# State-space layer on one core: order of the C spread, of one decay pair behind the Silu, and which even product is GpSimd's

## The diff under test

GpSimd's even product is number 12 of sixteen, no longer 10. On TensorE the spread of C for unit u + 2 stands ahead of the sum of unit u, but for those units with side transposes that have no job; before it stood behind the sum, but for units that had both. At a unit whose product is GpSimd's, TensorE now does the odd sum and the side transposes first and the fill after them. On ScalarE the decays of unit 44 are issued at 40, right behind the Silus, no longer at 42.

```diff
-    C_EVEN = (10,)
+    C_EVEN = (12,)
...
                     for u in range(0, UN, 2):
-                        if turned(u + 3) and u + 3 < UN:
-                            fill(u + 3, b)
-                        elif u + 3 > UN and not last:
-                            fill(u + 3 - UN, b + 1)
-                        if u:
-                            total(u - 1, b)
-                        elif not (isinstance(b, int) and b == 0):
-                            total(UN - 1, b - 1)
-                        if not c_pool(u):
+                        c = SIDE.get(u)
+
+                        def fill_next():
+                            if u + 3 > UN:
+                                if not last:
+                                    fill(u + 3 - UN, b + 1)
+                            elif turned(u + 3):
+                                fill(u + 3, b)
+
+                        def total_odd():
+                            if u:
+                                total(u - 1, b)
+                            elif not (isinstance(b, int) and b == 0):
+                                total(UN - 1, b - 1)
+
+                        def spread_next():
+                            if ph.has(c):
+                                pe.wait_ge(s_ce, (at(ph, c[0]) * 4 + c[1]) * 3 + (c[2] + 1))
+                            if u + 2 < UN and not c_pool(u + 2):
+                                spread_c(ph, u + 2)
+                            elif u + 2 == UN and not last:
+                                spread_c(ph, 0)
+                        if c_pool(u):
+                            total_odd()
+                            if ph.has(c):
+                                side(c[1], c[2], at(ph, c[0]))
+                            fill_next()
+                        else:
+                            fill_next()
+                            total_odd()
                             pe.wait_ge(s_hc, b * NCD + (c_dve_of(u) + 1))
-                        c = SIDE.get(u)
-                        if ph.has(c):
-                            side(c[1], c[2], at(ph, c[0]))
+                            if ph.has(c):
+                                side(c[1], c[2], at(ph, c[0]))
                         job_of(ph, u)
-                        early = ph.has(c) and u in JOBS
-                        if not early:
+                        if ph.has(c) and u not in JOBS:
                             total(u, b)
-                        if ph.has(c):
-                            pe.wait_ge(s_ce, (at(ph, c[0]) * 4 + c[1]) * 3 + (c[2] + 1))
-                        if u + 2 < UN and not c_pool(u + 2):
-                            spread_c(ph, u + 2)
-                        elif u + 2 == UN and not last:
-                            spread_c(ph, 0)
-                        if early:
+                            spread_next()
+                        else:
+                            spread_next()
                             total(u, b)
                         job_of(ph, u + 1)
...
                         if u + 2 < UN:
-                            decay(ph, u + 2, b)
+                            if u != SILU_AT + 2:
+                                decay(ph, u + 2, b)
...
                         if u == SILU_AT:
                             silus(ph, not last, True, b)
+                            decay(ph, u + 4, b)
```

## The computation

```python
def step(h, inp):
    u, dt, Bl, Cl = inp
    dA = jnp.exp(dt[..., None] * A)
    h = h * dA + (dt * u)[..., None] * Bl[:, :, None, :]
    y = jnp.einsum('bkdn,bkn->bkd', h, Cl)
    return (h, y)
...
_, ys = lax.scan(step, h0, (us, dt_t, B_t, C_t))
out_y = ys.transpose(1, 2, 3, 0) + Dsr[None, :, :, None] * xs
...
y = (y - mu) / jnp.sqrt(var + 1e-05) * ln_w + ln_b
y = y * jax.nn.silu(z)
return y @ out_proj_w.T
```

## Baseline

| | before |
| --- | --- |
| median of 3 runs | 27016.82 us |
| profiled execution | 27017.94 us, span 27016.1 us |
| granted TensorE clock, mean | 0.958 |
| TensorE busy | 21747.3 us (80%) |
| VectorE busy | 24925.4 us (92%) |
| ScalarE busy | 23842.3 us (88%) |
| GpSimd busy | 23352.2 us (86%) |
| from 5000 to 10000 us: VectorE, ScalarE, GpSimd, TensorE busy | 4753.41, 4523.14, 4771.47, 4063.69 us |

### Profiler output for the unedited kernel

One profiled execution on the slowest core, in us unless ns is written; L12 is line 12 of the kernel. 1 busy time (PEld: TensorE's weight loads), 2 busy tenths in 40 slices (PEclk: granted clock), 3 DMA queues, 4 the chain that ended last, 5 costly groups with the idle time before them and its releaser, 6 DMA issues.

```text
span 27016.1 us, 494797 instructions
## 1 busy us (share of the span) xinstructions
PE 21747.3 (80%) x144686; PEld 16542.5 (61%) x144686; DVE 24925.4 (92%) x23231; ACT 23842.3 (88%) x49162; POOL 23352.2 (86%) x10372
## 2 busy tenths in 40 slices
PE   5997688888888888888888888888888888888887
PEld 1775466666666666666666666666666666666666
DVE  6776799999999999999999999999999999999999
ACT  5886789999998999989899998999999999999998
POOL 4000799999999999999999999999999999999999
PEclk8998899999999999999999999999999999999999
DMA  4113333333333333333333333333333333333333
GB/s 159 53 53 116 113 109 106 107 109 106 107 107 108 106 109 107 105 109 107 107 107 108 107 107 108 107 107 108 107 108 108 107 109 106 108 108 107 107 110 96
DMA packets 2188707, 2865.47 MB, mean 106 GB/s; under 512 B 695003, under 2 KB 964859, under 8 KB 2177787
## 3 DMA queue, kind: packets, MB, share of 16 engines
q1 hardware_dynamic: 2181978, 2803.33, 33.8%
q10 hardware_dynamic: 4608, 33.82, 0.3%
HBM read 2667.01 MB, written 169.74 MB: 105 GB/s over the span
## 4 chain that ended last, share of the span: by engine, by line
ACT 34%; PE 24%; issue 16%; DVE 11%; POOL 3%; ACTq 1%; DVEq 0%; POOLq 0%
DVE hst L1593 10%; ACT dAs L1460 9%; PE yps L1298 8%; ACT dbT L1482 8%; ACT dA L1460 6%; PE dbx L1283 5%; PE misc L1199 5%; PE misc L1218 2%; ACT vab L1415 2%; POOL hc L1670 1%; PE misc L1235 1%; DVE hc L1601 1%; ACT dbx L1460 1%; POOL dbu L1656 1%; PE cps L1260 1%
## 5 line engine op out<-in xcount | busy, mean ns | idle before, releaser
L1656 POOL TENSOR_TENSOR dbu<-dtu,bb 128x1024 f32<-128x1024 f32 x4096 | 9707.4, 2377 | 1030.0 <-DVE hst L1593 1019.6
L1593 DVE TENSOR_TENSOR_SCAN hst<-dA,dbu 128x1024 f32<-128x1024 f32 x4096 | 9338.3, 2280 | 539.0 <-ACT dA L1460 463.2
L1670 POOL TENSOR_TENSOR hc<-hst,cc 128x1024 f32<-128x1024 f32 x4096 | 9743.8, 2379 | 3.4 <-DVE hst L1593 3.4
L1298 PE MATMUL yps<-ident,hc 128*128 128x128 f32 x65536 | 8866.9, 281 | 329.9 <-POOL hc L1670 302.0
L1298 PEld LDWEIGHTS yps<-ident,hc 128*128 128x128 f32 x65536 | 7889.3, 146 | 1457.6 <-issue 868.9
L1593 DVE TENSOR_TENSOR_SCAN hst<-dAs,dbx 128x1024 f32<-128x1024 f32 x3584 | 8110.4, 2263 | 86.2 <-ACT dAs L1460 71.8
L1283 PE MATMUL dbx<-ident,dbT 128*128 128x128 f32 x28672 | 4077.1, 288 | 3114.0 <-DVE hst L1593 2605.3
L1482 ACT ACTIVATE dbT<-dtuT,bT 128x256 f32<-128x256 f32 x14336 | 6124.4, 495 | 18.2
L1283 PEld LDWEIGHTS dbx<-ident,dbT 128*128 128x128 f32 x28672 | 3326.6, 146 | 4449.5 <-DVE hst L1593 3191.0
L1460 ACT ACTIVATE dA<-dtv,aneg 128x508 f32<-128x508 f32 x8192 | 5289.4, 678 | 392.3 <-DVE hst L1593 387.1
L1460 ACT ACTIVATE dAs<-dtv,aneg 128x508 f32<-128x508 f32 x7168 | 4740.7, 710 | 308.0 <-DVE hst L1593 308.0
(11 more groups left out here) (188 smaller groups left out, 24975.3 us busy)
## 6 DMA issues: line engine op xcount, KB each, us to landing
bb<-l_bscr SPq DMA_DIRECT2D x1024, 1024.0 KB, 5.7
cc<-l_bscr SPq DMA_DIRECT2D x1024, 1024.0 KB, 5.5
bx<-l_bscr SPq DMA_DIRECT2D x1024, 256.0 KB, 6.1
xg<-xgp SPq DMA_DIRECT2D x512, 85.0 KB, 2.3
xgp<-xb ACTq DMA_DIRECT2D x32, 1032.0 KB, 9.7
xt<-in_x_dram SPq DMA_DIRECT2D x128, 256.0 KB, 2.8
l_xnT<-xo SPq DMA_DIRECT2D x128, 256.0 KB, 2.0
xn<-l_xnT SPq DMA_DIRECT2D x256, 128.0 KB, 2.2
```

The lines of the kernel that those rows point to most:

```text
L1298: mm = pe.matmul(yps[:, p, f * P:(f + 1) * P], hc[:, u % HB, f * 512 + p * P:f * 512 + (p + 1) * P], ident[:], is_transpose=True, start=fi ...
L1593: nc.vector.tensor_tensor_scan(hst[:, v % 4, way], decays.rearrange("p f c -> p (f c)")[:, way], inputs.rearrange("p f c -> p (f c)")[:, way],
L1656: nc.gpsimd.tensor_tensor(to, dtu[:, step % 2], row.unsqueeze(1).to_broadcast([P, 2, 512]), ALU.mult).then_inc(s_inp, 1)
L1670: nc.gpsimd.tensor_tensor(hc[:, v % HB].rearrange("p (f c) -> p f c", f=2), hst[:, v % 4].rearrange("p (f c) -> p f c", f=2), row.unsqueez ...
```

## A guess before measuring

No engine alone was taken to set the pace; VectorE's recurrence loses small waits. Gains of 0.4, 0.1, 0.2 and 0.5 us sum to 1.2 us a block, 150 us over 128 blocks: 26865 us, range 26640 to 27010.

## Timing with the edit

About level: a run takes 0.19% less time than it did.

The changed kernel takes 26965.29 us (median of 20 runs, 26932.82 to 27003.09), the kernel before 27018.44 us on the same footing (20 runs). The ratio is 0.9981 with a 95% interval of 0.9975 to 0.9988: 53 us, or 0.2%, faster. The profiled execution of the changed kernel has a span of 26979.5 us.

What follows compares the result with a forecast made beforehand.

Steps and rivals of the forecast that it cites:

- the 0.4 us at the Silu: Behind the Silu, earlier decays of 44 and the product of 42 in VectorE's wait gain only 0.4 us a block.
- The block start: Early spread of C ends the product's wait, but the next decays wait for the projection's copy: 0.1 us a block.
- The 0.2 us elsewhere: Early spread of C, at places other than the block start: 0.2 us a block gained.
- The term for number 12: Third side transposition needs no VectorE product ahead, ScalarE gets its copy sooner: perhaps 0.5 us a block.
- The strongest way to the other side: GpSimd's input for each next step comes 2.4 us later; 0.6 us waits add 310 us: 27175 us; slower 0.09.

## Looking back

### Why the prediction was right in direction and wrong in size

The main cause of the measured outcome: the change joins a part that gains 170 us with two that, on top of it, take most of it back. GpSimd's even product at number 12 alone brought the kernel from 27018.63 to 26848.41 us. With the early spread added it took 26889.69 us, and with the decays of unit 44 ahead as well, which is the whole change, 26965.29 us. The decays ahead cost 76 us there, and 42 us when they were the only change (27060.14 us). The parts do not add up: timed alone, the three give 170 and 64 us faster and 42 us slower, 193 us faster together, and the whole gives 53.

- Forecast were 26865 us in a range of 26640 to 27010, faster with a chance of 0.74. The time was in the range and on the forecast side, but the gain was 53 us and not 150, a ratio of 0.9981, which is within 0.2%, given a chance of 0.17. Of the forecast 1.2 us a block, the traces' waits give 0.39 us (8.78 to 8.39 us). That the time fell into the range does not bear the sum out, as its second largest term, the 0.4 us at the Silu, had the wrong sign.

- The step that failed is the one on the Silu: ScalarE's work from the Silu to unit 48 is the same in either order, so the earlier decays, and the product of unit 42 that VectorE can now do while it waits for the scan of 44, together gain 0.4 us. Measured were 0.21 us more waiting there (3.45 to 3.66 us a block), 0.6 us from the forecast. With the decays in their old place and the product of 42 in the wait, it was 2.79 us, and 2.78 us without the early spread. So the product in the wait gained about 0.7 us, and the decays ahead lost 0.9 us there. Over the whole block the decays ahead cost 0.46 us of waits, as 0.39 us fewer at units 60 to 62 stand against the 0.9.

- What the step left out is what hangs on the scaling. The argument took ScalarE as the only chain behind the Silu. But TensorE's fill for unit 45 needs the scaling, and the side transposes, whose result ScalarE copies before it makes the decays of 46, stand behind that fill. With the decays ahead, TensorE idled 3.66 us instead of 2.03 before the fill, and the fill took 1.95 us instead of 1.10 (means of 30 blocks). ScalarE, without a gap before, waited 0.83 us for the side transposes. Wait by wait, 3.24 us at unit 44 became 0.70 us at 44, 1.48 us at 45 and 1.48 us at 46.

- That the slow start of the fill is what turns the move into a loss was shown by keeping TensorE busy with 20 extra transposes ahead of that fill: it took 1.07 us, ScalarE's gap was gone, and the three waits summed to 2.61 us in place of 3.66. That is about the 2.79 us of the old order. Without this delay the order of the decays is nearly neutral at the Silu, as the argument had it; with it, it costs 0.9 us there. With the decays ahead as the only change the same delays came up (1.20 us at 45, 0.76 us before the product of 44), but the Silu's sum grew by only 0.16 us (3.45 to 3.61 us) and the larger part of the loss lies at units 60 to 62 (0.76 to 1.18 us). Why it lies there stays open. The run as a whole was slower (27417.81 us), for a reason at the other end of the block that is told below.

- The block start was counted at 0.1 us, since the next decays wait for the projection's copy. The mechanism is there: with the spread alone the wait before the product fell from 2.06 to 1.11 us and 0.98 us came up before the scan of unit 4, so nothing was left. In the whole change 0.39 us was gained (2.06 to 1.67 us), but 0.28 us of it comes with number 12 alone (1.78 us). The block that the step read also had more in it than a sum ahead of the spread: TensorE had stood idle for 3.72 us before the block's first fill, and made it at a granted clock of 0.50:

```profile
15129.66 1.97 PE L1283 MATMUL dbx<-ident,dbT 128*128 128x128 f32 x8 [3.72 <-issue]
```

- The 0.2 us elsewhere that the spread was to bring did not show at units 16 to 21: with the spread alone the wait there is handed on in three pieces (1.46 to 1.50 us). The 0.23 us more there in the whole change (1.69 us) came with number 12, which alone gives 1.67 us.

- The term for number 12, 0.5 us outside the Silu, came out where that part was the only change, but as a balance: the waits fell by 1.19 us a block, 0.67 us of it at the Silu and 0.52 us elsewhere. Gained were 0.40 us at unit 30, 0.34 us at units 60 to 62 and 0.28 us at the block start; lost were 0.21 us at units 16 to 21, 0.20 us before the softplus and 0.23 us before unit 53. In the whole change 0.40 us at unit 30 and 0.62 us at units 60 to 62 went away, and against them stand 0.36 us more before the softplus (0.27 to 0.63 us) and 0.24 us more before unit 53, neither of which the sum had.

- The strongest way to the other side, GpSimd's later input for the next step, did not happen: VectorE's wait for that engine's inputs was 19.7 us from 5000 to 25000 us before, and 9.8 us in the changed kernel.

- What stays open is why the early spread gains 64 us alone (26954.33 us) and loses 41 us on top of number 12 (26848.41 to 26889.69 us). The two intervals of the last pair overlap, though their runs do not, and the traces give 0.34 us more waiting a block: 0.24 us more before the scan of unit 15, 0.11 us before that of 62 and 0.10 us before the softplus behind unit 7, against 0.30 us less at the block start. I have not isolated it.

- Open too is the share of the loop's top. TensorE's idle time there that is put down to "issue" was 182.8 us from 5000 to 25000 us before, 179.8 us with the spread alone and 177.2 us with the decays alone, but 53.1 us with number 12 alone, 57.8 us with number 12 and the spread, and 36.6 us in the changed kernel. It shrank with number 12 and the order on TensorE that goes with it, and no run held it fixed. So part of the 170 us may be its, and not that of the moved product.

### What to carry to other kernels

When an instruction is moved ahead on an in-order engine, ask what else hung on the one that it overtakes: here one engine's order was judged alone, and the other engine that it fed started late, at half clock, and handed the delay back. Here the wait of VectorE was filled better with work that VectorE had to do anyway (the product of 42, 0.7 us fewer waits a block) than by moving another engine's work. And when a change bundles several moves, time each of them alone and in the bundle: 0.2% from the bundle hid 0.6% from one of its parts, and the early spread, faster by 64 us alone, came out 41 us slower on top of that part.

### What the runs showed of the hardware

- TensorE's clock fell over a short idle time. Behind 3.66 us of idling the fill ran at a granted clock of 0.50, which is 1.2 GHz, and took 1.95 us; behind 2.03 us in the kernel before it took 1.10 us. Behind 2.3 to 2.8 us of idling both levels occur: with number 12 alone the same fill took from 1.09 us at a clock of 1.00 to 1.96 us at 0.50 (57 blocks), and with the spread alone 1.09 us at 1.00 in all of 95 blocks.

- Added instructions cost far more than their own time here. With twenty transposes of 2.40 us together, in idle time, the kernel took about 450 us more, and TensorE stopped at the top of the loop: from 5000 to 25000 us 104 waits of 293.4 us together, up to 6.1 us long, against 40 waits of 36.6 us without them. The profile puts them down to "issue". The Trainium skill, in "Runtime: NRT & Kernel Launch", section "Instruction fetch mechanics", says that a taken branch whose target is outside the instruction memory's current pages forces a fetch of that page and stalls the engine. The place agrees, at the first instructions behind the loop's branch; that a fetch is the cause no run here shows.

- ScalarE's two table loads around the Silus took 1.28 us each. The Trainium skill gives 1283 ns for a load in "ScalarE: Activation LUTs", section "What ACT_TABLE_LOAD costs", and the trace agrees with 1.28.
